# Attention logits of a graph network: the leaky part on ScalarE, the log-counts and a row term summed in PSUM by TensorE

## The edit

ScalarE now makes relu(0.8 d + 0.8 a_s), where the row d comes ready from DRAM with the row of a_s, and adds 0.2 a_s as the bias of the exponential. TensorE sums the rest in PSUM: an identity times the log-counts, which are split once per pass of layer 2 into two float32r parts (layer 3 uses those of the second), and a two-row matrix of ones times the row 0.2 d - m, also in two parts: six matmuls of 320 columns per logit tile, two tiles ahead. One VectorE addition joins the two. The row 0.2 d - m takes five small transpositions per head, stays in SBUF and makes no DRAM trip. Cut to its core:

```diff
-        rowM = arena[:, 1280:2560].rearrange("p (b n) -> p b n", b=2)
         zt = arena[:, 2560:5760].rearrange("p (b n) -> p b n", b=NG)
         pt = arena[:, 5760:7040].rearrange("p (b n) -> p b n", b=2)
-        alT = arena[0:H3, 7680:8320]
-        rowZ = arena[:, 8320:9600].rearrange("p (b n) -> p b n", b=2)
+        alT = arena[0:2 * H3, 7680:8320]
+        rowD = arena[:, 8320:9600].rearrange("p (b n) -> p b n", b=2)
...
+        cl_hi, cl_lo = (t[:].rearrange("p j k n -> p (j k n)")[:, 0:NG * NP].rearrange("p (g n) -> p g n", g=NG) for t in (w_hi, w_lo))
...
-        mcol = sb("mcol", [P, 2, 2, NG])
+        mcol = sb("mcol", [P, 2, NG])
+        mpart = sb("mpart", [P, 2, NG, 2], F32R)
...
+        def terms(b):
+            return ps[:, 4 * b:4 * b + 2, 0:NP // 2]
...
-                sp.dma_start(rows_d[n, 0:H, :], alT[0:H, :]).then_inc(s["row_st"], 16)
+                sp.dma_start(rows_d[n, 0:2 * H, :], alT[0:2 * H, :]).then_inc(s["row_st"], 16)
                 sp.wait_ge(s["row_st"], 16)
                 for j in range(min(H, 2)):
                     spread(rows_d[n, j:j + 1, :], j, rowS, s[f"rs{j}"])
+                for j in range(min(H, 2)):
+                    spread(rows_d[n, H + j:H + j + 1, :], j, rowD, s[f"rd{j}"])
                 if bias is not None:
                     vector(bias, v)
 
-                def head(it, j, more):
-
-                    hd = 2 * it + j
-                    sp.wait_ge(s["row_cp"], hd + 2)
-                    sp.dma_start(terms_d[n, ds(hd, 1)].rearrange("o k (g p) -> (o k g) p", p=P), hrow[:, j, :]).then_inc(s["row_st"], 16)
-                    if more:
-                        spread(rows_d[n, ds(hd + 2, 1), :], j, rowS, s[f"rs{j}"])
-                    sp.wait_ge(s["row_st"], 16 * hd + 32)
-                    sp.wait_ge(s["z_ok"], 5 * hd + 5)
-                    spread(terms_d[n, ds(hd, 1), 0, :], j, rowZ, s[f"rd{j}"])
-                    sp.wait_ge(s["l_ok"], 5 * hd + 5)
-                    spread(terms_d[n, ds(hd, 1), 1, :], j, rowM, s[f"rm{j}"])
-                if H == 1:
-                    head(0, 0, False)
-                else:
+                def pair(it):
+
+                    for j in range(2):
+                        sp.wait_ge(s["row_cp"], 2 * it + j + 2)
+                        spread(rows_d[n, ds(2 * it + j + 2, 1), :], j, rowS, s[f"rs{j}"])
+                    for j in range(2):
+                        sp.wait_ge(s["z_ok"], 5 * (2 * it + j) + 5)
+                        spread(rows_d[n, ds(2 * it + j + 2 + H, 1), :], j, rowD, s[f"rd{j}"])
+                if H > 1:
                     with sp.Fori(0, H // 2 - 1) as it:
-                        for j in range(2):
-                            head(it, j, True)
-                    for j in range(2):
-                        head(H // 2 - 1, j, False)
+                        pair(it)
...
+            def logs(n):
+
+                if n == 0:
+                    act.wait_ge(S["ct_ln"], 1)
+                for t in range(NG):
+                    act.activation(cl_hi[:, t, :], CT[:, t, :], cp).then_inc(S["cl_hi"], 1)
...
             def head_rows(n, it, j):
 
                 s = A[n]
                 hd = 2 * it + j
-                if not (isinstance(it, int) and it == 0):
-                    act.wait_ge(s["row_st"], 16 * hd)
                 act.wait_ge(s["row_tp"], hd + 2)
-                act.activation(hrow[:, j, :], ps[0:2 * NG, 2 + j, 0:P], cp).then_inc(s["row_cp"], 1)
+                act.activation(mrow[0:2, j, :], psf[0:2, 1024:1024 + NP], cp).then_inc(s["row_cp"], 1)
...
-                    act.activation(zt[:, t, :], rowZ[:, j % 2, :], ACT.Identity,
-                                   bias=al[:, 0, t, ds(2 * it + j, 1)]).then_inc(s["z_ok"], 1)
+                    act.activation(zt[:, t, :], rowD[:, j % 2, :], rl,
+                                   bias=AL[n][:, t, 3, ds(2 * it + j, 1)], scale=0.8).then_inc(s["z_ok"], 1)
 
                 def e(it, i):
 
-                    act.wait_ge(s["d_ok"], 10 * it + i + 1)
+                    act.wait_ge(s["l_ok"], 10 * it + i + 1)
                     if H > 1:
                         act.wait_ge(s["o_mm"], 10 * it + i + 1)
-                    act.activation(out_tile(i % 2, i % NG), zt[:, i % NG, :], ACT.Exp).then_inc(s["p_ok"], 1)
+                    act.activation(out_tile(i % 2, i % NG), zt[:, i % NG, :], ACT.Exp,
+                                   bias=AL[n][:, i % NG, 2, ds(2 * it + i // NG, 1)]).then_inc(s["p_ok"], 1)
...
-                        if i % NG == 3 and not last:
+                        if i % NG == 4 and not last:
...
+
+            def logs(n):
+
+                for t in range(NG):
+                    dve.wait_ge(S["cl_hi"], NG * n + t + 1)
+                    ins = dve.tensor_tensor(cl_lo[:, t, :], CT[:, t, :], cl_hi[:, t, :].bitcast(F32), ALU.subtract)
+                ins.then_inc(A[n]["cl_ok"], 1)
...
-                    dve.scalar_tensor_tensor(mcol[:, j, 1, :].unsqueeze(2), d, 0.2, m, ALU.mult, ALU.subtract)
-                    dve.tensor_tensor(mcol[:, j, 0, :].unsqueeze(2), d, m, ALU.subtract).then_inc(s["mx_ok"], 1)
-
-            def leaky(n, it, i):
+                    dve.scalar_tensor_tensor(mpart[:, j, :, 0:1], d, 0.2, m, ALU.mult, ALU.subtract)
+                    dve.scalar_tensor_tensor(mcol[:, j, :].unsqueeze(2), d, 0.2, m, ALU.mult, ALU.subtract).then_inc(s["mx"], 1)
+                    dve.wait_ge(s["mx"], 8 * hd + 8)
+                    dve.tensor_tensor(mpart[:, j, :, 1:2], mcol[:, j, :].unsqueeze(2), mpart[:, j, :, 0:1].bitcast(F32),
+                                      ALU.subtract).then_inc(s["mx_ok"], 1)
+
+            def logits(n, it, i):
 
                 s = A[n]
                 k = 10 * it + i
-                j, t = i // NG, i % NG
-                if t == 0:
-                    dve.wait_ge(s[f"rm{j}"], 16 * it + 16)
-                dve.wait_ge(s["z_ok"], k + 11)
-                dve.sem_inc(S["dve_nop"], 1)
-                dve.scalar_tensor_tensor(zt[:, t, :], rowM[:, j, :], al[:, 2, t, ds(2 * it + j, 1)], zt[:, t, :],
-                                         ALU.add, ALU.max).then_inc(s["l_ok"], 1)
-
-            def masked(n, it, i):
-
-                s = A[n]
                 t = i % NG
-                dve.wait_ge(s["l_ok"], 10 * it + i + 11)
-                dve.tensor_tensor(zt[:, t, :], zt[:, t, :], CT[:, t, :], ALU.add).then_inc(s["d_ok"], 1)
+                dve.wait_ge(s["z_ok"], k + 1)
+                dve.wait_ge(s["c_ok"], k + 1)
+                z = zt[:, t, :].rearrange("p (b n) -> p b n", b=2)
+                dve.tensor_tensor(z, z, terms(i % 2), ALU.add).then_inc(s["l_ok"], 1)
...
-                        leaky(n, it, i)
-                        if i:
-                            masked(n, it, i - 1)
+                        logits(n, it, i)
...
             def head_rows(n, it, j):
 
                 s = A[n]
                 hd = 2 * it + j
-                if not (isinstance(it, int) and it == 0):
-                    pe.wait_ge(s["row_cp"], hd)
+                pe.wait_ge(s["row_cp"], hd + 1)
                 pe.wait_ge(s["mx_ok"], hd + 1)
-                pe.transpose(ps[0:2 * NG, 2 + j, 0:P], mcol[:, j].rearrange("p k g -> p (k g)"), ident[:]).then_inc(s["row_tp"], 1)
+                for g in range(NG):
+                    ins = pe.transpose(psf[0:2, 1024 + P * g:1024 + P * (g + 1)], mpart[:, j, g, :].bitcast(F32), ident[:])
+                ins.then_inc(s["row_tp"], 1)
+
+            def log_terms(n, it, i):
+
+                s = A[n]
+                j, t = i // NG, i % NG
+                if t == 0:
+                    pe.wait_ge(s["row_cp"], 2 * it + j + 2)
+                if not (isinstance(it, int) and it == 0 and i < 2):
+                    pe.wait_ge(s["l_ok"], 10 * it + i - 1)
+                for b in range(2):
+                    c = slice(NP // 2 * b, NP // 2 * (b + 1))
+                    acc = terms(i % 2)[:, b, :]
+                    pe.matmul(acc, ident_r[:], cl_hi[:, t, c], start=True, stop=False)
+                    pe.matmul(acc, ident_r[:], cl_lo[:, t, c], start=False, stop=False)
+                    ins = pe.matmul(acc, ones_r[0:2, :], mrow[0:2, j, c], start=False, stop=True)
+                ins.then_inc(s["c_ok"], 1)
+
+            def first_terms(n):
+
+                if n < 2:
+                    pe.wait_ge(A[n]["cl_ok"], 1)
+                for i in range(2):
+                    log_terms(n, 0, i)
...
+                def one(it, j, t, last):
+                    i = 5 * j + t
+                    k = 10 * it + i
+                    b = i % 2
+                    if not (last and i >= 2 * NG - 2):
+                        log_terms(n, it + (i + 2) // (2 * NG), (i + 2) % (2 * NG))
...
+            first_terms(1)
+            for i in range(2, NG):
+                log_terms(1, 0, i)
```

(97 more changed lines are left out.)

## What the kernel has to compute

```python
h = (x @ W).reshape(n, heads, out_c)
al_s = jnp.einsum('nhc,hc->nh', h, a_src)
al_d = jnp.einsum('nhc,hc->nh', h, a_dst)
e = jax.nn.leaky_relu(al_s[src] + al_d[dst], 0.2)
m = jax.ops.segment_max(e, dst, num_segments=n)
ex = jnp.exp(e - m[dst])
z = jax.ops.segment_sum(ex, dst, num_segments=n)
alpha = ex / (z[dst] + 1e-16)
out = jax.ops.segment_sum(h[src] * alpha[:, :, None], dst, num_segments=n)
```

## The kernel as it stood

| what | value |
|---|---|
| time, median of 3 | 2480.52 us |
| the profiled execution | 2485.18 us, span 2483.4 us |
| share of the span busy | PE 84%, PEld 71%, DVE 48%, ACT 28%, POOL 22% |
| eight heads of layer 2, first `z` to last weighted tiles | 1998.6 to about 2096 us of the span |
| one head of layer 3, `mcol` written for successive heads | 2352.37 and 2367.38 us: 15.0 us |
| twelve heads of layer 3, first `z` to last matmul | 2287.15 to 2460.8 us |
| mean granted TensorE clock over the span | 0.879 of full |

### Profiler output for the unedited kernel

How to read it: one execution, slowest core, us unless ns; L and a number is a source line. 1 busy time by engine, 2 the same in 40 slices (tenths; PEclk the granted TensorE clock), 3 DMA queues, 4 the chain that set the end, 5 groups by cost and what they waited for, 6 DMA issues and landing times.

```text
span 2483.4 us, 34116 instructions
## 1 busy us (share of the span) xinstructions
PE 2080.4 (84%) x10546; PEld 1769.5 (71%) x10547; DVE 1193.7 (48%) x2113; ACT 696.2 (28%) x899; POOL 557.1 (22%) x586
## 2 busy tenths in 40 slices
PE   3999879989997799879999999967989657667885
PEld 3999876467887685479999999964566656637775
DVE  5841222244342362345555555442233689546995
ACT  1222220012221020024444544530010255113553
POOL 0001765600007716412222221104610000000000
PEclk9999989989999799989999999978989866775555
DMA  3565547824444248637777877757830022001221
GB/s 108 153 188 173 166 109 258 273 96 144 140 151 149 62 132 276 212 127 240 251 253 260 260 261 252 242 184 238 274 117 7 18 80 88 12 24 43 64 64 53
DMA packets 206670, 385.13 MB, mean 155 GB/s; under 512 B 19347, under 2 KB 174373, under 8 KB 206590
## 3 DMA queue, kind: packets, MB, share of 16 engines
q1 hardware_dynamic: 173934, 253.16, 31.5%
q0 software_dynamic: 31216, 128.89, 16.9%
q10 hardware_dynamic: 1440, 1.97, 0.2%
HBM read 295.56 MB, written 88.39 MB: 155 GB/s over the span
## 4 chain that ended last, share of the span: by engine, by line
PE 59%; DVE 15%; issue 11%; DMA 7%; POOL 3%; ACT 2%; DVEq 1%; another core or an unknown queue 1%; SPq 0%; ACTq 0%; POOLq 0%
PE ps L1553 35%; PE ps L1461 12%; DMA arena<-in_L_gnn_W_rel 3%; POOL counts L483 2%; DVE arena L1244 2%; DVE arena L1267 2%; DVE arena L1275 1%; PE ps L1679 1%; PE ps L1753 1%; PE ps L1566 1%; PE ps L1720 1%; DMA arena<-U,ix 1%; PE ps L1447 1%; PE ps L1445 1%; PE ps L1406 1%
## 5 line engine op out<-in xcount | busy, mean ns | idle before, releaser
L1553 PE MATMUL ps<-w_hi,hT_hi 128*128 128x384 f32 x2172 | 771.0, 355 | 68.9 <-DVE hT_lo L991 28.2
L1553 PE MATMUL ps<-w_hi,hT_lo 128*128 128x384 f32 x2172 | 743.4, 342 | 4.3 <-issue 4.2
L1553 PE MATMUL ps<-w_lo,hT_hi 128*128 128x384 f32 x2172 | 743.3, 342 | 1.8 <-issue 1.7
L1553 PEld LDWEIGHTS ps<-w_hi,hT_hi 128*128 128x128 f32 x2172 | 421.6, 194 | 83.3 <-issue 43.5
L1553 PEld LDWEIGHTS ps<-w_lo,hT_hi 128*128 128x128 f32 x2172 | 421.7, 194 | 4.6 <-issue 4.4
L1553 PEld LDWEIGHTS ps<-w_hi,hT_lo 128*128 128x128 f32 x2172 | 420.2, 193 | 6.6 <-issue 6.6
L1461 PE MATMUL ps<-arena,onehot 128*128 128x512 f32 x1008 | 346.3, 497 | 25.1 <-DVE onehot L944 8.5
L1461 PEld LDWEIGHTS ps<-arena,onehot 128*128 128x128 f32 x1008 | 186.0, 191 | 186.0 <-issue 176.1
L473 POOL DMA_INDIRECT arena<-U,ix x252 | 249.2, 989 | 207.7 <-PE ps L1461 89.3
L1720 PE MATMUL ps<-R,arena 128*128 (+2 forms) x1000 | 211.2, 394 | 62.9 <-ACT arena L732 62.9
L1720 PEld LDWEIGHTS ps<-R,arena 128*128 128x128 f32 x1000 | 201.5, 305 | 79.3 <-issue 76.4
(11 more groups left out here) (226 smaller groups left out, 2154.4 us busy)
## 6 DMA issues: line engine op xcount, KB each, us to landing
arena<-in_L_gnn_W_rel SPq DMA_DIRECT2D x74, 1152.0 KB, 5.6
U<-arena SPq DMA_DIRECT2D x292, 192.0 KB
arena<-in_L_gnn_W SPq DMA_DIRECT2D x36, 1152.0 KB
U<-z SPq DMA_DIRECT2D x28, 864.0 KB
arena<-terms_d SPq DMA_DIRECT2D x42, 320.0 KB, 3.8
arena<-rows_d SPq DMA_DIRECT2D x21, 320.0 KB, 3.6
arena<-in_L_gnn_root SPq DMA_DIRECT2D x4, 1152.0 KB
arena<-U,ix POOLq DMA_INDIRECT x252
```

Of the source, the lines that this page charges most:

```text
L1553: ins = pe.matmul(acc, l, r[:, j, kt, :], start=(n == 0), stop=(n == 3 * KT - 1))
```

## A guess before measuring

TensorE was taken to become the limit, with its clock deciding. From 2480 us: 0 for eight heads, -14 for twelve, -15 for starts, 29 off in all, about 2450 us; range 2412 to 2530.

## On the chip

The kernel now needs 6.6% more time.

The changed kernel takes 2650.37 us (median of 10 runs, 2631.21 to 2669.53) against 2489.56 us for the kernel before on the same chips. The ratio is 1.066, 95% interval 1.0617 to 1.0702: slower by 6.6%.

The account below looks back on a forecast made before the run.

Parts of the forecast that it names:

- VectorE loses one pass over each tile, about 4 us a head: Per head, one of two VectorE passes over five tiles of 0.82 us goes, about 4 us, leaving some 11 us.
- TensorE becomes the limit: In the heads, TensorE needs about 11 us a head at full clock and 21 at half, against VectorE's some 11.
- A term matmul costs 0.145 us at full and 0.28 us at half clock: Each added 320-column matmul, priced from dense 384-column ones; six per tile take 0.9 us at full or 1.7 at half clock.
- the 11 to 12 foreseen: Head time at full clock: about 11 us of TensorE work, about 12 us a head expected.
- A mostly full clock in the eight heads: In the eight heads, denser TensorE work keeps a mostly full clock: about 12 us a head, as now; change 0.
- A changing clock in layer 3, 14 us a head: In layer 3, TensorE's clock changes; a head takes about 14 us instead of 15; -14 us for twelve heads.
- The slow case: Layer 3: clock stays 0.50, a head takes 21 us, +72 us, total about 2535; slower by over 1%: chance 0.27.
- The starts gain 5 us each: At each of three pass starts, a 3.7 us DRAM copy and its store leave the chain: about 5 us each.

## Afterwards

### Why the prediction was wrong

The prediction said 2450 us (range 2412 to 2530), faster; measured were 2650.37 us, slower by 6.6%. The main cause is the product with the two-row operand, the row product, which is two of the six matmuls per logit tile (the term matmuls) that TensorE was given. With all 128 rows in it (126 of zeros, the same six matmuls per tile) the kernel took 2439.54 us, 2.3% below the kernel before, and without the six matmuls 2435.02 us. Its price has two parts. Going from a matmul of 128 rows to one of two and back leaves weight loads uncovered, and TensorE's clock stayed at 0.50 all through layer 3, where it rose within 4 us of the first term matmul when the row product had 128 rows. The change had made TensorE the engine that sets the pace, so both parts fell on the end.

- **VectorE loses one pass over each tile, about 4 us a head: right.** VectorE was busy 14.0 us of a head of 15.0 in layer 3 (93%) and about 10.4 of 25.8 after (40%). In the kernels without the term matmuls or with 128 rows a head takes 11 to 13 us, where it took 15.0.
- **TensorE becomes the limit: right.** It is busy without a break from 2313.2 to 2621.1 us in layer 3, and VectorE waits 247 us for the row product.
- **A term matmul costs 0.145 us at full and 0.28 us at half clock: this is the step that failed.** It was taken from the kernel's dense matmuls, where every operand has 128 rows, and put at nothing what the two-row operand does to the matmuls beside it. The price holds where all operands have 128 rows: there each of the six takes 0.27 us at half clock and 0.15 at full. With two rows the six take 2.77 us a tile at half clock in place of 1.6, which is 5.8 us a head. At full clock a head is 14.5 us in place of the 11 to 12 foreseen. That alone ate the gain of VectorE: 14.5 is hardly less than the 15.0 of layer 3 before, and more than the 12.2 to 13.6 between the maxima of the first pass.
- **A mostly full clock in the eight heads: right in the clock, wrong in the time.** It was 1.00 from 2023 us on, after a start at 0.50 in which one head took 20.7 us. The pass, with what comes just behind it, grew by about 20 us where no change was foreseen. The 12 us a head that the prediction gave for the kernel before were too low for most of the heads: four of the six intervals between their maxima were 13.6 us, at a mean clock of 0.66 from 2003 to 2093 us.
- **A changing clock in layer 3, 14 us a head: wrong.** The granted clock was 0.50 throughout and a head took 25.8 us. The slow case had been named with this mechanism, but at 21 us a head, because the uncovered loads were not in it. (The 14 us that the sum takes off for twelve heads are 12 by its own 15 and 14 us a head.) At (25.8 - 15.0) us for each of twelve heads this is 130 of the 131 us by which layer 3 grew. At 14.5 us a head, as two-row kernels took at full clock, it would have lost nothing there; so the clock is worth (25.8 - 14.5) x 12 = 136 us, an estimate from two kernels' heads. That the low clock comes with the two-row operand is shown: when the row product had 128 rows, the clock rose within 4 us of the first term matmul of layer 3, in blocks as narrow as before. That it follows from the gaps is shown only in part. When they were halved by setting the two row products side by side, it rose too, in the profiled run after some 90 us of layer 3, and the median was 2472.59 us. But without the term matmuls, and so without these gaps, it was 0.50 through the heads of layer 3 as well, and a head took 11 to 13 us.
- **The starts gain 5 us each: wrong.** In layer 3 the time from the second head's maximum to the first weighted tile was 2292.21 - 2281.97 = 10.2 us before and 2321.91 - 2311.58 = 10.3 us after. The copy through DRAM is gone, but TensorE has 18 term matmuls in line before the first tile is weighted, 2313.18 to 2321.51 us, 8.3 us at half clock. With 128 rows in the row product the same stretch took 7.4 us, and without the term matmuls 7.4 as well. So even without the uncovered loads a start gains 2.8 us and not 5, and with them nothing. Ahead of the first pass ScalarE's split of the log-counts adds 3.13 us to the chain of waits.

The Trainium skill, page "TensorE: Matmul & The Clock Gate", says in its section "Step-by-step: what each phase is for" that weight loads are pulled ahead of running matmuls where the row groups don't conflict or the background weight buffer is the target, and that their time does not depend on the row count. On the time the trace agrees: an exposed load took 0.28 us for two rows and 0.29 for 128. Loads were pulled ahead while all operands had 128 rows: 0.27 us for 320 columns at half clock, nothing left for the load. They were not where the row count changes: of each three matmuls, 1.39 us instead of 0.80, with two rows as with 64. The section "Why this matters for your kernels" of that page of the Trainium skill gives a single matmul of 32 rows the time of one with 128. As a rule for its surroundings in a stream of 128-row matmuls, that would have put this kernel near 2440 us; measured were 2650.37.

What is not settled is when the clock rises. In the same two-row first pass it rose after 22 us in one profiled execution and after 100 in another, and with 64 rows one run in four took 120 us less than the others at a higher mean clock. In layer 3, with the six term matmuls in every tile, it did not rise at all in 308 us as changed, after 89 us with the two row products side by side, after 74 us with blocks of 97 columns, and after 3 us with 128 rows. These are profiles of one execution each. They do not show what decides it, nor whether the gaps or the number of rows at work count.

### What to carry to other kernels

Before work is moved to TensorE to relieve another engine, price it by matmuls that have the same operand shapes and the same neighbours, and at both clock levels, since TensorE may be the limit afterwards. A small operand between matmuls of 128 rows is not small: fill it with zeros to 128 rows, or, where that can't be done, put all products of that shape side by side. Here the first took 2650.37 us to 2439.54 and the second to 2472.59; against the kernel before on the same chips that is 0.977 and 0.998 of its time.

### What the runs showed of the hardware

- A change of the number of rows between two matmuls leaves the second's weight load uncovered, in both directions. For 320 columns at half clock, two matmuls of 128 rows and one of two take 1.39 us instead of 0.80, and with one of 64 rows it is the same: two loads of 0.28 to 0.29 us. With two such products back to back the change is paid once for both (six matmuls in 2.17 us instead of 2.77).
- A TensorE that is busy 100% of the time by the profile can stay at 1.2 GHz for 300 us (2313.2 to 2621.1 us): the busy share counts matmuls that wait for their weights. With 128 rows in the row product the same pass had 2.4 GHz from 2278.6 us on. Gaps are not the only way to a low clock: without the term matmuls, the float32 tiles of 65 columns and the small transpositions kept TensorE busy without a break from 2265.7 to 2407.1 us, at 1.2 GHz throughout.
- More work can take less time: blocks of 97 columns instead of 65 in layer 3 took the two-row kernel from a ratio of 1.066 to 1.0261, through the clock alone.
